# Attention scores as twelve 32-row matmuls per group of four heads, where there were eight 128-row ones with masked q

## The chip, the cores and the metric

The kernel runs on one core of a Trainium2 chip. A core has a matrix engine (TensorE, "PE" in the rows, its weight loads "PEld"), a vector engine (VectorE, "DVE"), an activation engine (ScalarE, "ACT"), GpSimd ("POOL") and SyncE ("SP"), which issues most transfers. Each engine runs its own instruction stream in order; they meet at semaphores. SBUF and PSUM are the on-chip memories; PSUM has eight banks, named bank0 to bank7 here. The metric is the device time of one execution in microseconds (us).

## What is computed

Cross-attention of 8 batches of 100 tokens to a context of 361 rows, width 256, 16 heads of 16 columns, followed by a quantized gated FFN. Cut to what matters here:

```python
def attention(src, dst, mask, Wq, Wk, Wv, Wo, rel_bias):      # src (8,361,256), dst (8,100,256)
    q = (dst @ Wq.T).reshape(B, T_q, H, D_K)                   # H = D_K = 16
    k = (src @ Wk.T).reshape(B, T_k, H, D_K)
    v = (src @ Wv.T).reshape(B, T_k, H, D_K)
    scores = jnp.einsum('bqhd,bkhd->bhqk', q, k)
    bias = rel_bias[:, rp_bucket]                              # by the distance of the positions
    scores = jnp.where(mask, scores + bias[None], -1e9)
    attn = jax.nn.softmax(scores, axis=-1)
    out = jnp.einsum('bhqk,bkhd->bqhd', attn, v).reshape(B, T_q, H * D_K)
    return out @ Wo.T

x = x + attention(ctx, layernorm(x), ...)
x = x + ffn(layernorm(x), w_gate, w_up, w_down)                # 4-bit weights, 16-bit activations
```

## The kernel before

The program has three stages.

**The jobs.** A list `jobs` of PE products is worked off by PE, one PSUM bank each: for each batch two k jobs (L438), three v jobs (L445); before batch 6 four transposes of the normalized tokens (L420); last eight q jobs (L428). ACT copies each result out of its bank (k: L662 and L663, q: L657). For k and q, DVE then makes the low half, the product less its rounded high half (k: L860 and L862, q: L855). Between its k jobs DVE also finds the FFN weights' block scales (`wmax` L806, `wscale` L808), normalizes tokens (L801), rounds the weights (L814, L815) and, after the last k job, fills constants (L841). POOL meanwhile makes the context's low halves (L316), divides and scales the weights (L361, L367) and adds bias and mask (L349). PE reuses a bank only when ACT and DVE are through with it, and the next stage starts only when all q jobs have been copied out by both.

**Attention.** 128 heads in 32 groups of four (`i`). The index `n` counts heads. Banks 0 to 3 hold scores, 4 and 5 transposed probabilities, 6 and 7 outputs. For one head:

- POOL and DVE prepare the group's q once: `select_heads` (L334, POOL, high part) and `mask_low` (L831, DVE, four instructions, low part) write into `qm` a copy of q for each head in which the rows of the other heads are zero.
- PE makes the scores: two matmuls (L466) over 128 rows, 64 rows with k high and 64 with k low, once against q high and once against q low. They run three heads ahead of the transposes.
- DVE adds bias and mask and finds the row's extreme (`biased`, L897, an instruction with a short read of its accumulator behind it), ACT takes the exponential (`exponent`, L688), PE transposes (three, L506), ACT copies the transpose to SBUF (L701), PE multiplies with v (`weigh`, L486; three fp32 products, which stand in the rows as six records).
- For each group DVE inverts the sums (`invert_sums`, L907) and normalizes (`normalize`, L916, two instructions), ACT stages v (`stage_values`, L682), and POOL adds bias and mask in two instructions (`add_mask`, L349).

The heads of the first two groups and of the last two are written out; the rest is a loop on each engine over two groups a turn. PE's order in it is: scores of head n+3, transposes of head n, `weigh` of head n-1. The waits of these steps:

```python
                if not first:

                    pe.wait_ge(z_done, m - 3)
```

`z_done` counts the heads that DVE has taken from their score banks, so the fourth bank gives PE its lead.

**FFN.** After attention PE multiplies with Wo (L553), turns the FFN weights (L538), then gate and up, the activation, and down (L588, L597). POOL scales the last two weight matrices (L367) as soon as its last `add_mask` is issued.

Of the kernel before, what the change touches and what calls it, by code (L numbers as in the profile page):

```python
# [7 lines left out]
ALU = mybir.AluOpType  # L8
ACT = mybir.ActivationFunctionType
# [9 lines left out]
P = 128  # L19
# [5 lines left out]
NH = NI * GH  # L25
KC = DM // P
# [39 lines left out]
def build(nc, x, ctxT, mask, wqT, wkT, wvT, woT, relT, w_gate, w_up, w_down, onehot, hmask, ident, out):  # L66
    rel_row = nc.dram_tensor("rel_row", [H, NREL], F32, kind="Internal")

    with ExitStack() as ctx:
# [22 lines left out]
        hmask_sb = sb("hmask_sb", [P, GH])  # L92
# [4 lines left out]
        wq_sb = region_w[:, 0:2 * KC * DM].rearrange("p (c g m) -> p c g m", c=KC, g=NG)  # L97
# [16 lines left out]
        qh, ql = (region_q[:, m * NI * TQ:(m + 1) * NI * TQ].rearrange("p (i n) -> p i n", i=NI) for m in range(2))  # L114

        kst = region_k[:].rearrange("p (i n) -> p i n", i=NI)
        v_sb = region_v[0:KT, :].rearrange("p (i t h d) -> p i t h d", i=NI, t=NT, h=GH)
        qm = sb("qm", [P, 2, 2, GH, TQ], F32R)
# [49 lines left out]
        qm_high, qm_low, bias_ready, v_ready = sem("qm_high"), sem("qm_low"), sem("bias_ready"), sem("v_ready")  # L168
# [29 lines left out]
        jobs += [("q", g, hf) for hf in range(2) for g in range(NG)]  # L198
# [19 lines left out]
        first_q = jobs.index(("q", NG - 1, 0))  # L218
# [21 lines left out]
        def _(sp):  # L240
            sp.dma_start(wk_sb, wkT.rearrange("(c p) m -> p c m", p=P)).then_inc(loaded["wk"], 16)
            for b in range(B):
# [11 lines left out]
                if b == 5:  # L254
                    sp.dma_start(wq_sb, wqT.rearrange("(c p) g m -> p c g m", p=P)).then_inc(loaded["wq"], 16)
# [30 lines left out]
        def _(pool):  # L286
# [10 lines left out]
            nc.gpsimd.memset(kst[:, :, TK:].bitcast(F32), 0.0).then_inc(fill_done, 1)  # L297
# [29 lines left out]
            def select_heads(g, i):  # L327


                pool.wait_ge(loaded["const"], 64)  # L330

                if not (isinstance(i, int) and i < 2):
                    pool.wait_ge(scores_ready, i * GH - GH)
                nc.gpsimd.tensor_tensor(  # L334
                    qm[:, g % 2, 0], qh[:, bass.ds(i, 1), :].bitcast(F32).to_broadcast([P, GH, TQ]),
                    hmask_sb[:].unsqueeze(2).to_broadcast([P, GH, TQ]), ALU.mult).then_inc(qm_high, 1)

            def add_mask(b, g, i):

                for h in (0, GH // 2):  # L340
                    taken = i * GH - 2 * GH + h + GH // 2
                    if not isinstance(i, int):
                        taken = pool.to_reg(taken)

                    pool.wait_ge(mask_done, 1)

                    if not (isinstance(i, int) and i < 2):
                        pool.wait_ge(z_done, taken)
                    nc.gpsimd.tensor_tensor(  # L349
                        mbias[:, g % 2, h:h + GH // 2], bias_sb[:, g * GH + h:g * GH + h + GH // 2, :],  # L350
                        mask_add[:, bass.ds(b, 1), :].to_broadcast([TQ, GH // 2, TK]), ALU.add).then_inc(bias_ready, 1)
# [23 lines left out]
            for g in range(2):  # L375
                add_mask(0, g, g)

            pool.wait_ge(act_evac, first_q + 1)
            pool.wait_ge(dve_evac, dve_after(first_q))
            for g in range(NG):  # L380
                select_heads(g, g)
                if g >= 2:
                    add_mask(0, g, g)

            pool.wait_ge(act_evac, last_job["q"] + 1)
            pool.wait_ge(dve_evac, dve_after(last_job["q"]))
            with nc.gpsimd.Fori(1, B) as b:
                for g in range(NG):
                    select_heads(g, b * NG + g)
                    add_mask(b, g, b * NG + g)  # L390
# [14 lines left out]
        def _(pe):  # L405
# [48 lines left out]
            def scores(j, m, i, first):  # L454

                bk = bank[j % 4]
                u = (j // GH) % 2
                if j % GH == 0:

                    pe.wait_ge(qm_high, i + 1)  # L460
                    pe.wait_ge(qm_low, i + 1)
                if not first:

                    pe.wait_ge(z_done, m - 3)
# [6 lines left out]
            def weigh(p, j):  # L471


                i = p * 2 + j // GH
# [3 lines left out]
                pe.wait_ge(pt_ready, p * 8 + j + 1)  # L478
                if j % GH == 0:

                    pe.wait_ge(v_ready, i + 1)

                    if not (isinstance(i, int) and i < 2):
                        pe.wait_ge(attn_done, i - 1)
# [6 lines left out]
            def two_steps(p, last):  # L491
                static = isinstance(p, int)
                for j in range(8):
                    if not (last and j + 3 >= 8):
                        m = p * 8 + (j + 3)
                        jj = (j + 3) % 8
                        scores(jj, m, p * 2 + (j + 3) // GH, static and m < 4)
                    n = p * 8 + j
                    bk = bank[4 + j % 2]

                    pe.wait_ge(prob_ready, n + 1)

                    if not (static and n < 2):
                        pe.wait_ge(pt_ready, n - 1)
                    for t in range(NT):
                        mm = nc.tensor.transpose(bk[0:KT, t * TQ:(t + 1) * TQ], prob[:, j % 4, t * KT:(t + 1) * KT],  # L506
                                                 ident_sb[0:TQ, 0:TQ])
                    mm.then_inc(t_ready, 1)
                    if j > 0:
                        weigh(p, j - 1)  # L510
                    elif not (static and p == 0):
                        weigh(p - 1, 7)

# [3 lines left out]
            for m in range(3):  # L517
                scores(m, m, 0, True)
            two_steps(0, False)
            with nc.tensor.Fori(1, NI // 2 - 1) as p:  # L520
                two_steps(p, False)
            two_steps(NI // 2 - 1, True)
            weigh(NI // 2 - 1, 7)


# [103 lines left out]
        def _(act):  # L629
            act.dma_start(wv_sb[:], wvT.rearrange("(c p) m -> p c m", p=P)).then_inc(loaded["wv"], 16)  # L630
            act.dma_start(ident_sb[:], ident).then_inc(loaded["const"], 16)
            act.dma_start(hmask_sb[:], hmask).then_inc(loaded["const"], 16)
# [14 lines left out]
            for n, (kind, a, c) in enumerate(jobs):  # L647
# [8 lines left out]
                elif kind == "q":  # L656
                    ins = nc.scalar.copy(  # L657
                        qh[:].rearrange("p (b g) q -> p b g q", g=NG)[:, c * B // 2:(c + 1) * B // 2, a, :],
                        bk[:, 0:HALF].rearrange("p (b q) -> p b q", q=TQ))
# [17 lines left out]
            def stage_values(i, u):  # L677


                if not (isinstance(i, int) and i < 2):  # L680
                    act.wait_ge(o_ready, i * GH - GH)
                nc.scalar.copy(v_st[:, u].rearrange("p t a (c w) -> p (t a) c w", c=2)[:, :, :, 0:DK],  # L682
                               v_sb[:, bass.ds(i, 1)].rearrange("p i t (a c) d -> p (i t a) c d", c=2)).then_inc(v_ready, 1)

            def exponent(p, j, m):

                act.wait_ge(z_done, m + 1)
                nc.scalar.activation(prob[:, j % 4, 0:TK], prob[:, j % 4, 0:TK], ACT.Exp, bias=nmax[:, j % 4:j % 4 + 1],  # L688
                                     scale=-1.0).then_inc(prob_ready, 1)

            def two_steps(p, last):
                for j in range(8):
                    n = p * 8 + j
                    if not (last and j == 7):
                        exponent(p, (j + 1) % 8, n + 1)

                    act.wait_ge(t_ready, n + 1)
                    if not (isinstance(n, int) and n < 4):

                        act.wait_ge(o_ready, n - 3)  # L700
                    nc.scalar.copy(pT[:, j % 4, :], bank[4 + j % 2][0:KT, 0:NT * TQ]).then_inc(pt_ready, 1)  # L701
                    if j == 1:
                        stage_values(p * 2 + 1, 1)
                    if j == 5 and not last:
                        stage_values(p * 2 + 2, 0)
# [4 lines left out]
            stage_values(0, 0)  # L710
            exponent(0, 0, 0)
            two_steps(0, False)
            with nc.scalar.Fori(1, NI // 2 - 1) as p:
                two_steps(p, False)
# [433 lines left out]
```

## Time and profile before

| | |
|---|---|
| median of 3 runs | 379.47 us (377.44 to 380.92) |
| profiled execution, whole time | 377.93 us |
| its span, first to last instruction | 376.1 us |
| stage of the jobs | 0 to 78.1 us |
| attention, first score matmul to last product with v | 78.1 to 273.9 us |
| Wo and FFN | 273.9 to 376.1 us |
| mean granted TensorE clock | 0.917 |

The profiled time holds 1.83 us beside the span. A busy share is an average over stages with different limits, so the stages are read one at a time.

### The profile page before, as it was taken

How to read it: one execution, taken by the hardware profiler on the slowest of the kernel's cores; microseconds unless marked ns; L12 is line 12 of the kernel's file. 1: busy time of each engine (PE TensorE's matmuls, PEld its weight loads, DVE VectorE, ACT ScalarE, POOL GpSimd, SP SyncE). 2: the span in 40 equal slices, each digit the busy share in tenths (PEclk: the TensorE clock that was granted, in tenths of full speed). 3: DMA queues.
4: the chain of work that ended last, by engine and by line, in shares of the span. 5: the costliest groups of instructions: out<-in, count | busy, mean ns of one | idle time of the engine just before them, and what ended most of it. 6: DMA issues, size and time to landing. Idle time of an engine off the chain costs nothing.

```text
span 376.1 us, 6952 instructions
## 1 busy us (share of the span) xinstructions
PE 303.1 (81%) x2014; PEld 262.3 (70%) x2014; DVE 315.7 (84%) x706; ACT 206.6 (55%) x437; POOL 169.4 (45%) x155
## 2 busy tenths in 40 slices
PE   0299479989999999999999999994995399800494
PEld 0299469568888888888888888883884399700493
DVE  1339997989999999999999999999477656999953
ACT  3189255357666676666766667662512345949201
POOL 1448749346575665756657567575034000000000
PEclk9999687999999999999999999997898589955599
DMA  8985400000000000000000000000000000000002
GB/s 230 304 307 136 112 3 0 0 2 1 3 0 0 0 0 0 0 0 0 0 0 0 0 0 0 0 0 0 0 2 1 0 2 1 0 0 0 0 2 87
DMA packets 6749, 11.20 MB, mean 30 GB/s; under 512 B 563, under 2 KB 4643, under 8 KB 6636
## 3 DMA queue, kind: packets, MB, share of 16 engines
q1 hardware_dynamic: 6096, 10.42, 9.4%
q10 hardware_dynamic: 560, 0.33, 0.3%
q0 software_dynamic: 80, 0.29, 0.3%
q8 instruction: 7, 0.11, 0.1%
q14 instruction: 6, 0.05, 0.0%
HBM read 10.19 MB, written 0.85 MB: 29 GB/s over the span
## 4 chain that ended last, share of the span: by engine, by line
PE 66%; DVE 15%; issue 9%; ACT 4%; POOL 2%; DMA 2%; SPq 0%; DVEq 0%; POOLq 0%; ACTq 0%
PE bank L486 22%; PE bank L466 17%; PE bank L506 11%; PE bank L597 4%; PE bank L588 4%; PE bank L428 3%; PE bank L438 3%; PE bank L445 2%; DMA region_ctx<-in_ctxT 2%; DVE wscale L808 2%; DVE part L1059 1%; DVE wmax L806 1%; DVE region_k L862 1%; DVE region_k L860 1%; DVE region_ctx L1049 1%
## 5 line engine op out<-in xcount | busy, mean ns | idle before, releaser
L688 ACT ACTIVATE region_ctx<-region_ctx,nmax 100x361 f32<-100x361 f32 x128 | 76.4, 597 | 56.5 <-DVE nmax L897 56.5
L349 POOL TENSOR_TENSOR region_ctx<-region_bias,mask_add 100x722 f32<-100x722 f32 x64 | 96.8, 1535 | 0.0
L486 PE MATMUL bank<-region_w,region_x 121*64 121x100 f32 x768 | 94.2, 259 | 0.0
L831 DVE TENSOR_SCALAR qm<-region_q,hmask_sb 128x100 fp32r (+1 forms) x128 | 93.1, 787 | 0.0
L486 PEld LDWEIGHTS bank<-region_w,region_x 121*64 121x64 f32 x768 | 69.2, 137 | 12.6 <-issue 0.4
L466 PE MATMUL bank<-region_k,qm 128*100 (+1 forms) x256 | 73.1, 369 | 1.2 <-ACT region_q L657 1.2
L897 DVE CUSTOM_DVE_ANT_0 region_ctx<-bank,region_ctx 100x361 f32<-100x361 f32 x128 | 63.3, 514 | 7.0 <-PE bank L466 4.5
L506 PE MATMUL bank<-ident_sb,region_ctx 100*121 100x100 f32 x384 | 60.6, 267 | 5.8 <-ACT region_ctx L688 5.8
L506 PEld LDWEIGHTS bank<-ident_sb,region_ctx 100*121 100x121 f32 x384 | 57.7, 186 | 8.2 <-ACT region_ctx L688 6.4
L334 POOL TENSOR_TENSOR qm<-region_q,hmask_sb 128x400 fp32r<-128x400 f32 x32 | 27.3, 854 | 70.9 <-PE bank L466 65.3
L701 ACT COPY region_w<-bank 121x300 f32<-121x300 f32 x128 | 51.1, 400 | 14.6 <-PE bank L506 14.5
L466 PEld LDWEIGHTS bank<-region_k,qm 128*100 128x100 f32 x256 | 32.5, 165 | 17.4 <-ACT region_q L657 1.9
L438 PE MATMUL bank<-region_q 128*128 128x362 f32 x96 | 21.3, 382 | 16.4 <-POOL region_q L316 16.2
L588 PE MATMUL bank<-region_q,region_k 128*128 128x400 f32 x144 | 28.8, 362 | 6.8 <-DVE region_q L1014 6.8
L588 PEld LDWEIGHTS bank<-region_q,region_k 128*128 128x128 f32 x144 | 28.0, 201 | 7.3 <-issue 7.2
L597 PE MATMUL bank<-region_q,region_k 128*128 128x400 f32 x48 | 11.8, 382 | 25.9 <-DVE region_q L1094 25.9
L438 PEld LDWEIGHTS bank<-region_q 128*128 128x128 f32 x96 | 19.4, 231 | 17.4 <-issue 17.4
L401 POOL PARTITION_ALL_REDUCE gmax<-amax x5 | 1.8, 356 | 61.0 <-DVE amax L1030 54.8
L597 PEld LDWEIGHTS bank<-region_q,region_k 128*128 128x128 f32 x48 | 10.1, 217 | 26.3 <-issue 26.3
L907 DVE RECIPROCAL rsum<-bank 128x100 f32<-128x100 f32 x32 | 24.7, 773 | 3.0 <-PE bank L486 3.0
L445 PE MATMUL bank<-region_q 128*121 128x256 f32 x144 | 20.6, 301 | 5.0 <-DVE region_k L862 5.0
L445 PEld LDWEIGHTS bank<-region_q 128*121 128x121 f32 x144 | 20.2, 204 | 5.2 <-issue 5.2
(102 smaller groups left out, 365.2 us busy)
## 6 DMA issues: line engine op xcount, KB each, us to landing
region_ctx<-in_ctxT SPq DMA_DIRECT2D x8, 363.0 KB, 10.8
region_bias<-rel_row SPq DMA_DIRECT2D x1, 2256.2 KB
x_sb<-in_x SPq DMA_DIRECT2D x1, 800.0 KB
out_y<-x_sb SPq DMA_DIRECT2D x4, 200.0 KB
region_ffw<-in_w_gate SPq DMA_DIRECT2D x1, 768.0 KB, 12.9
region_ffw<-in_w_up SPq DMA_DIRECT2D x1, 768.0 KB, 15.0
region_ffw<-in_w_down SPq DMA_DIRECT2D x1, 768.0 KB, 15.0
region_w<-in_wqT SPq DMA_DIRECT2D x1, 512.0 KB, 10.2
```

The source lines that it names most:

```text
L349: nc.gpsimd.tensor_tensor(mbias[:, g % 2, h:h + GH // 2], bias_sb[:, g * GH + h:g * GH + h + GH // 2, :], mask_add[:, bass.ds(b, 1), :].to ...
L438: mm = nc.tensor.matmul(bk[:, 0:TKE], wksplit[:, ws, k, c * P:(c + 1) * P], csplit[:, a % CSLOTS, xs, k, 0:TKE], start=(k == 0 and (ws, xs ...
L445: mm = nc.tensor.matmul(bk[0:KT, 0:DM], csplit[:, a % CSLOTS, xs, k, c * KT:(c + 1) * KT], wvsplit[:, ws, k, :], start=(k == 0 and (ws, xs ...
L466: mm = nc.tensor.matmul(bk[0:TQ, 0:TKE], qm[:, u, part_no, j % GH, :], kst[:, bass.ds(i, 1), :].rearrange("p a n -> p (a n)"), start=(part ...
L486: mm = nc.tensor.matmul(o, v_st[:, u, t, pair, second * HW:(second + 1) * HW], pT[:, j % 4, t * TQ:(t + 1) * TQ], start=(not second and t ...
L506: mm = nc.tensor.transpose(bk[0:KT, t * TQ:(t + 1) * TQ], prob[:, j % 4, t * KT:(t + 1) * KT], ident_sb[0:TQ, 0:TQ])
L588: mm = nc.tensor.matmul(bank_of(r)[:, 0:HALF], wT[:, m, ws, k * FF + fc * P:k * FF + (fc + 1) * P], xq[:, xs, k, hf * HALF:(hf + 1) * HALF ...
L597: mm = nc.tensor.matmul(bank[2 * hf + dm][:, 0:HALF], wT[:, 2, ws, k * DM + dm * P:k * DM + (dm + 1) * P], oq[xs][:, k, hf * HALF:(hf + 1) ...
L688: nc.scalar.activation(prob[:, j % 4, 0:TK], prob[:, j % 4, 0:TK], ACT.Exp, bias=nmax[:, j % 4:j % 4 + 1], scale=-1.0).then_inc(prob_ready, 1)
L701: nc.scalar.copy(pT[:, j % 4, :], bank[4 + j % 2][0:KT, 0:NT * TQ]).then_inc(pt_ready, 1)
L831: ins = nc.vector.tensor_scalar(qm[:, u, 1, h, :], ql[:, bass.ds(i, 1), :].rearrange("p a n -> p (a n)").bitcast(F32), hmask_sb[:, h:h + 1 ...
L897: nc.vector.tensor_tensor_reduce(out=prob[:, j % 4, 0:TK], in0=bank[j % 4][0:TQ, 0:TK], in1=mbias[:, (j // GH) % 2, j % GH, :], scale=-1.0 ...
```

## The change

Scores are now made from tiles of 32 rows, two heads to a tile. k is no longer split over two halves of 64 rows: a k job gives 128 rows of eight heads (a "set"), and `kst` keeps a high and a low copy of them, each from one instruction over 128 partitions. q is kept as `qst`, high and low, and each of these twice: once with the odd heads' rows zeroed, once with the even heads' (`pmask`, a column of ones and zeros by head parity, is multiplied in as the q jobs are copied out). A group is now four heads of the same parity of one set, one in each 32-row tile. A score is the sum of three products (high-high, high-low, low-high as in `PRODUCTS`) over 32 rows, so a group takes 12 matmuls, product by product, and within a product tile by tile, each tile to its own bank. There are four q jobs where there were eight. `select_heads` and `mask_low` are gone. The loops are written out. PE issues all 12 score matmuls of group i+1 in one block, after `weigh(4i+1)`, and waits ahead of it until DVE has taken all four heads of group i.

```diff
-        wq_sb = region_w[:, 0:2 * KC * DM].rearrange("p (c g m) -> p c g m", c=KC, g=NG)
+        wq_sb = region_w[:, 0:KC * DM].rearrange("p (c s m) -> p c s m", c=KC, s=SETS)
...
-        qh, ql = (region_q[:, m * NI * TQ:(m + 1) * NI * TQ].rearrange("p (i n) -> p i n", i=NI) for m in range(2))
+        qst = region_q[:, 0:2 * NI * TQ].rearrange("p (z a b s n) -> p z a b s n", z=2, a=2, b=B, s=SETS)
...
-        jobs += [("q", g, hf) for hf in range(2) for g in range(NG)]
+        jobs += [("q", s, hf) for hf in range(2) for s in range(SETS)]
...
-            def scores(j, m, i, first):
...
-                for part_no in range(2):
-                    mm = nc.tensor.matmul(bk[0:TQ, 0:TKE], qm[:, u, part_no, j % GH, :],
-                                          kst[:, bass.ds(i, 1), :].rearrange("p a n -> p (a n)"),
-                                          start=(part_no == 0), stop=(part_no == 1))
-                mm.then_inc(scores_ready, 1)
+            def scores(i):
...
+                b, st, par = i // NG, i // 2 % SETS, i % 2
+                if i > 0:
+                    pe.wait_ge(z_done, i * GH)
+                for n, (zk, zq) in enumerate(PRODUCTS):
+                    for r in range(GH):
+                        rows = slice(r * 2 * DK, (r + 1) * 2 * DK)
+                        mm = nc.tensor.matmul(bank[r][0:TQ, 0:TKE], qst[rows, zq, par, b, st, :], kst[rows, b * SETS + st, zk, :],
+                                              start=(n == 0), stop=(n == len(PRODUCTS) - 1))
+                        if n == len(PRODUCTS) - 1:
+                            mm.then_inc(scores_ready, 1)
...
+            scores(0)
+            for n in range(NH):
...
+                mm.then_inc(t_ready, 1)
+                if n > 0:
+                    weigh(n - 1)
+                if n % GH == 2 and n // GH + 1 < NI:
+                    scores(n // GH + 1)
...
+                    act.wait_ge(loaded["const"], 64)
+                    for par in range(2):
+                        ins = nc.scalar.activation(qst[:, 0, par, c * B // 2:(c + 1) * B // 2, a, :],
+                                                   bk[:, 0:HALF].rearrange("p (b q) -> p b q", q=TQ), ACT.Copy,
+                                                   scale=pmask_sb[:, par:par + 1])
                 elif kind == "k":
...
-                    nc.scalar.copy(kst[0:64, a * NG + 2 * c, 0:TK], bk[0:64, 0:TK])
-                    ins = nc.scalar.copy(kst[64:P, a * NG + 2 * c + 1, 0:TK], bk[64:P, 0:TK])
+                    ins = nc.scalar.copy(kst[:, a * SETS + c, 0, 0:TK], bk[:, 0:TK])
...
-            def mask_low(i, u):
...
+                    for par in range(2):
+                        high, low = (qst[:, z, par, c * B // 2:(c + 1) * B // 2, a, :] for z in range(2))
+                        ins = nc.vector.scalar_tensor_tensor(
+                            out=low, in0=bk[:, 0:HALF].rearrange("p (b q) -> p b q", q=TQ), scalar=pmask_sb[:, par:par + 1],
+                            in1=high.bitcast(F32), op0=ALU.mult, op1=ALU.subtract)
                 else:
...
+                    high, low = (kst[:, a * SETS + c, z, 0:TK] for z in range(2))
+                    ins = nc.vector.tensor_tensor(low, bk[:, 0:TK], high.bitcast(F32), ALU.subtract)
...
+            for i in range(NI):
+                for j in range(GH):
+                    biased(i * GH + j)
+                    if i > 0 and j == 2:
+                        invert_sums(i - 1)
+                if i > 0:
+                    normalize(i - 1)
```

PE, attention before, from the first scores on (L466 scores, L506 transposes, L486 `weigh`; its six records in the trace are these three instructions):

```order
L466 MATMUL bank<-region_k,qm 100x362 x8
L506 MATMUL bank<-ident_sb,region_ctx 121x100 x3
L466 MATMUL bank<-region_k,qm 100x362 x2
L506 MATMUL bank<-ident_sb,region_ctx 121x100 x3
L486 MATMUL bank<-region_w,region_x 64x100 x3
L466 MATMUL bank<-region_k,qm 100x362 x2
```

PE, the same place now (L439 scores, L477 transposes, L459 `weigh`):

```order
L439 MATMUL bank<-region_k,region_q 100x362 x12
L477 MATMUL bank<-ident_sb,region_ctx 121x100 x6
L459 MATMUL bank<-region_w,region_x 64x100 x3
L477 MATMUL bank<-ident_sb,region_ctx 121x100 x3
L459 MATMUL bank<-region_w,region_x 64x100 x3
L439 MATMUL bank<-region_k,region_q 100x362 x12
```

The scores of a group stand in one block, with no score matmul among the transposes and products of the other heads; the next block follows the third head's transposes.

DVE, a group of the attention stage before (L897 `biased` and its accumulator read, L831 `mask_low`, L907 `invert_sums`, L916 `normalize`; bank0 to bank3 are the scores of four heads):

```order
L831 TENSOR_SCALAR qm<-region_q,hmask_sb 128x100 x4
L897 ISA region_ctx,nmax<-bank0,region_ctx 100x361
L897 ISA nmax 100x1
L907 RECIPROCAL rsum<-bank6 128x100
L897 ISA region_ctx,nmax<-bank1,region_ctx 100x361
L897 ISA nmax 100x1
L916 TENSOR_TENSOR region_xT<-bank6,rsum 32x100 x2
```

DVE, a group now (L835, L845 and L855 are the same three steps):

```order
L835 ISA region_ctx,nmax<-bank2,region_ctx 100x361
L835 ISA nmax 100x1
L845 RECIPROCAL rsum<-bank6 128x100
L835 ISA region_ctx,nmax<-bank3,region_ctx 100x361
L835 ISA nmax 100x1
L855 TENSOR_TENSOR region_xT<-bank6,rsum 32x100 x2
```

`mask_low` is gone, and the reciprocal of the group before now stands ahead of this group's fourth head, where it stood ahead of a head of the next pair.

DVE, the copying out of the q jobs before and now (L855 before, L802 now; banks 5, 6, 7 and 0 hold the first four):

```order
L855 TENSOR_TENSOR region_q<-bank5,region_q 128x4x100
L855 TENSOR_TENSOR region_q<-bank6,region_q 128x4x100
L855 TENSOR_TENSOR region_q<-bank7,region_q 128x4x100
L855 TENSOR_TENSOR region_q<-bank0,region_q 128x4x100
L831 TENSOR_SCALAR qm<-region_q,hmask_sb 128x100 x8
```

```order
L802 SCALAR_TENSOR_TENSOR region_q<-bank5,pmask_sb,region_q 128x4x100 x2
L802 SCALAR_TENSOR_TENSOR region_q<-bank6,pmask_sb,region_q 128x4x100 x2
L802 SCALAR_TENSOR_TENSOR region_q<-bank7,pmask_sb,region_q 128x4x100 x2
L802 SCALAR_TENSOR_TENSOR region_q<-bank0,pmask_sb,region_q 128x4x100 x2
```

Eight instructions in both cases over all of the q jobs, but two to a job now, and no masking between them.

## Rows read from the trace of the kernel before

**Rows 1.** Busy us in a stretch: PE, PEld, DVE, ACT, POOL (x instructions); clock, DMA, GB/s.

```profile
150.00:200.00 50.00, 50.00 (x377) 41.98 (x375) 48.73 (x129) 33.74 (x78) 33.29 (x27) 1.00 0.00 0
```

**Rows 2.** The chain in the middle of attention: start us, us, what.

```profile
90.11 0.66 PE bank L486 x6
90.76 0.50 PE bank L466 x2
91.27 0.30 PE bank L506 x3
```

**Rows 3.** The page, costliest groups: busy us, mean ns of one, idle before.

```profile
L688 ACT ACTIVATE region_ctx<-region_ctx,nmax 100x361 f32<-100x361 f32 x128 | 76.4, 597 | 56.5 <-DVE nmax L897 56.5
...
L831 DVE TENSOR_SCALAR qm<-region_q,hmask_sb 128x100 fp32r (+1 forms) x128 | 93.1, 787 | 0.0
...
L907 DVE RECIPROCAL rsum<-bank 128x100 f32<-128x100 f32 x32 | 24.7, 773 | 3.0 <-PE bank L486 3.0
```

**Rows 4.** The timeline about 251 to 261 us, and L831's durations (ns min/median/max).

```profile
251.26 8.47 DVE L831 TENSOR_SCALAR qm<-region_q,hmask_sb 128x100 fp32r x4
...
253.60 5.51 POOL L367 TENSOR_TENSOR region_ffw<-region_ffw,wscale 128x1536 f32<-128x1536 f32 x2
...
260.86 0.93 PE L506 MATMUL bank<-ident_sb,region_ctx 100*121 100x100 f32 x3 [5.34 <-ACT region_ctx L688]
...
L831 DVE TENSOR_SCALAR qm<-region_q,hmask_sb x128: 256/265/7927, 72.8 to 259.5; 128x100 fp32r x112, 128x100 fp32r<-128x100 f32 x16
```

**Rows 5.** The chain at the end of attention, where no scores are left.

```profile
270.48 0.66 PE bank L486 x6
271.14 0.49 PE bank L506 x3
```

**Rows 6.** The timeline, PE and PEld, 181 to 183 us: start us, us, engine, line.

```profile
181.62 0.25 PEld L466 LDWEIGHTS bank<-region_k,qm 128*100 128x100 f32 x2
...
182.43 0.73 PE L486 MATMUL bank<-region_w,region_x 121*64 121x100 f32 x6
```

**Rows 7.** Single instructions, ns min/median/max: L466's weight loads, L486's matmuls.

```profile
L466 PEld LDWEIGHTS bank<-region_k,qm x256: 162/166/292, 78.1 to 268.5; 128*100 128x100 f32 x128
...
L486 PE MATMUL bank<-region_w,region_x x768: 249/249/429, 81.2 to 273.8; 121*64 121x100 f32 x192
```

**Rows 8.** The timeline where attention starts, 78 to 82 us.

```profile
78.14 1.51 PE L466 MATMUL bank<-region_k,qm 128*100 128x362 f32 x8 [1.24 <-ACT region_q L657]
78.86 0.54 DVE L897 CUSTOM_DVE_ANT_0 region_ctx<-bank,region_ctx 100x361 f32<-100x361 f32 x1 [0.82 <-PE bank L466]
79.44 1.08 ACT L688 ACTIVATE region_ctx<-region_ctx,nmax 100x361 f32<-100x361 f32 x2 [1.57 <-DVE nmax L897]
80.09 0.56 PE L506 MATMUL bank<-ident_sb,region_ctx 100*121 100x100 f32 x3 [0.44 <-ACT region_ctx L688]
80.69 0.41 ACT L701 COPY region_w<-bank 121x300 f32<-121x300 f32 x1 [0.17 <-PE bank L506]
81.22 0.73 PE L486 MATMUL bank<-region_w,region_x 121*64 121x100 f32 x6
```

**Rows 9.** The chain at the end of the jobs: last v jobs, q jobs.

```profile
64.01 2.14 PE bank L445 x18
66.15 10.76 PE bank L428 x32
```

**Rows 10.** DVE in the jobs' stage: the group of L860; then the timeline.

```profile
L860 DVE TENSOR_TENSOR region_k<-bank,region_k 64x361 fp32r<-64x361 f32 x16 | 8.5, 528 | 9.4 <-ACT region_k L663 9.0
...
35.89 5.66 DVE L808 TENSOR_SCALAR wscale<-wmax 128x48 f32<-128x48 f32 x1
...
49.00 3.84 DVE L801 TENSOR_SCALAR region_x<-x_sb,mv,rstd 100x256 f32<-100x256 f32 x4
...
66.63 1.43 DVE L814 TENSOR_SCALAR region_ffw<-region_ffw 128x1536 f32<-128x1536 f32 x1
...
70.73 2.02 DVE L855 TENSOR_TENSOR region_q<-bank,region_q 128x400 fp32r<-128x400 f32 x4
```

More of the change, by code:

```diff
@@ L374, in _ @@
             pool.wait_ge(bias_loaded, 16)
[L375 to L387, printed above, removed]
+            for b in range(B):
                 for g in range(NG):
-                    select_heads(g, b * NG + g)
-                    add_mask(b, g, b * NG + g)
+                    add_mask(b, g)
             scale_weights(1)
@@ L489, in weigh @@
                 mm.then_inc(o_ready, 1)
[L491 to L512, printed above, removed]
             pe.wait_ge(fill_done, FILLS)
             pe.wait_ge(pad_done, 1)
[L517 to L523, printed above, removed]
+            scores(0)
+            for n in range(NH):
+                j = n % 8
+                bk = bank[4 + j % 2]
+                pe.wait_ge(prob_ready, n + 1)
+                if n >= 2:
+                    pe.wait_ge(pt_ready, n - 1)
+                for t in range(NT):
+                    mm = nc.tensor.transpose(bk[0:KT, t * TQ:(t + 1) * TQ], prob[:, j % 4, t * KT:(t + 1) * KT],
+                                             ident_sb[0:TQ, 0:TQ])
+                mm.then_inc(t_ready, 1)
[3 more added lines that the diff above has]
+                    scores(n // GH + 1)
+            weigh(NH - 1)
             def turn_weights(r):
@@ L685, in exponent @@
-            def exponent(p, j, m):
-                act.wait_ge(z_done, m + 1)
-                nc.scalar.activation(prob[:, j % 4, 0:TK], prob[:, j % 4, 0:TK], ACT.Exp, bias=nmax[:, j % 4:j % 4 + 1],
-                                     scale=-1.0).then_inc(prob_ready, 1)
[L691 to L705, printed above, removed]
+                               v_sb[:, i:i + 1].rearrange("p i t (a c) d -> p (i t a) c d", c=2)).then_inc(v_ready, 1)
@@ L708, in _, with exponent @@
+            def exponent(n):
+                j = n % 4
+                act.wait_ge(z_done, n + 1)
+                nc.scalar.activation(prob[:, j, 0:TK], prob[:, j, 0:TK], ACT.Exp, bias=nmax[:, j:j + 1],
+                                     scale=-1.0).then_inc(prob_ready, 1)
             act.wait_ge(fill_done, FILLS)
             act.wait_ge(act_evac, len(jobs))
[L710 to L714, printed above, removed]
@@ L715, in _ @@
-            two_steps(NI // 2 - 1, True)
+            stage_values(0)
+            exponent(0)
+            for n in range(NH):
+                j = n % 8
+                if n + 1 < NH:
+                    exponent(n + 1)
+                act.wait_ge(t_ready, n + 1)
+                if n >= 4:
+                    act.wait_ge(o_ready, n - 3)
+                nc.scalar.copy(pT[:, j % 4, :], bank[4 + j % 2][0:KT, 0:NT * TQ]).then_inc(pt_ready, 1)
+                if n % GH == 1 and n // GH + 1 < NI:
+                    stage_values(n // GH + 1)
@@ L823, in _ @@
                 variance(c)
-            def mask_low(i, u):
-                if not (isinstance(i, int) and i < 2):
-                    dve.wait_ge(scores_ready, i * GH - GH)
-                for h in range(GH):
-                    ins = nc.vector.tensor_scalar(qm[:, u, 1, h, :], ql[:, bass.ds(i, 1), :].rearrange("p a n -> p (a n)").bitcast(F32),
-                                                  hmask_sb[:, h:h + 1], None, ALU.mult)
-                ins.then_inc(qm_low, 1)
             def fill():
@@ L1113 @@
     from concourse.bass_utils import run_bass_kernel_spmd
-    wq = np.asarray(L0_xattn_Wq).T.reshape(DM, NG, 1, GH * DK)
+    order = [st * SH * DK + (2 * r + par) * DK + d
+             for st in range(SETS) for par in range(2) for r in range(GH) for d in range(DK)]
     onehot = np.zeros((NBUCKET, NREL), np.float32)
```

131 lines of the change are left out of this document (42 added, 89 removed).

## The prediction

> **What bounds the kernel now.** I read busy time by stage first, then the chain of waits, then the timeline. In the middle of attention PE is busy for all of 50 us and DVE for 48.7; ACT and POOL have a third to spare [rows 1]. So two engines are at their limit, and taking work from one alone would give nothing. The chain names PE: one head is three pieces, 0.66 for the products with v, 0.50 for the scores, 0.30 for the transposes, 1.46 us in all [rows 2]; a group of four costs 5.85 and the 128 heads some 187 of attention's 195.9 us. DVE's load is mostly `mask_low`: 128 instructions of 787 ns mean, 93.1 us [rows 3]. Its median is only 265 ns and its longest 7927 [rows 4]: the rest is waiting. The longest shows for what: it starts at 251.26 and is over when POOL's two weight multiplications, 253.60 to 259.11, are. PE then stands idle for 5.34 us at 260.86 and comes back at half clock (its three transposes take 0.93 us there, and 0.56 after an idle at full clock [rows 8]).
>
> **Attention: what the two removals give.** `mask_low` goes. DVE's group is then four of L897 at 0.54 [rows 8], a reciprocal of 0.77 [rows 3] and two short products, under 3.6 us, far from a bound. Nothing left on DVE in this stage has the form that waited, so the hole at 251 to 260 us goes as well. Its price is what attention takes beyond its periods: heads at 1.46 for 124 and 1.15 for the last four make 185.6 us, the start 1.95 (78.14 to 80.09) [rows 2, 5, 8], so 195.9 leaves about 8.
>
> The Trainium skill (SBUF — State Buffer, "SBUF: two separate sides") says that the port pair that VectorE and GpSimd share is an exclusive lock, taken by VectorE instructions in a two-port mode or with two SBUF inputs; the 7927 ns instruction agrees, and by this rule an instruction that reads PSUM and one SBUF tensor, like `biased`, waits for nobody. The opposite, a hole that stays, would cost 8 us.
>
> `select_heads` goes from POOL, which has a third to spare: nothing.
>
> **Attention: the new scores.** Without scores a head costs 1.15 us on PE (0.49 + 0.66) [rows 5], so the two matmuls now cost 0.31, 0.155 each. The eight first ones in 1.51 [rows 8] give 0.19 at most; I take 0.165 for one stream of 362 columns. The count rises from 8 to 12 a group. What 12 cost depends on how far matmuls in different 32-row tiles run at once, which no row shows. The bounds:
> - No overlap at all: 12 x 0.165, and a load ahead, 2.1 us.
> - Full overlap of four, three rounds of 0.165: with a load and the change of tile shape 0.7 us.
> - Between them, the pace of loads. Two L466 loads span 0.25 us and one lasts 0.166, so a load of 100 columns follows another after 0.085 [rows 6, 7]. Six L486 matmuls of 0.249 span 0.73, so load and matmul follow at 0.096 or less. Nothing in the trace is quicker. Twelve loads at 0.085 make the last matmul start at 1.02; its stream and a gap of 0.1 (transposes take 0.19 more right behind `weigh`, 0.49 against 0.30, so 0.1 to 0.2) make 1.28 until transposes start.
>
> I take the last, S = 1.28, because it is the quickest pace that rows show, and it needs no more than two tiles streaming at once.
>
> **The price of the block.** All four banks must be taken by DVE before the 12 start, and the lead of three heads is gone: the next group's first head is ready only at the block's end. The steps, from rows 8: the first head's last matmul starts 0.25 after the first load (0.085 and 0.165), DVE at 78.86, so 0.47 from matmul to DVE; 0.58 to ACT; 0.65 to the transposes; from these 0.60 to the copy, and 0.53 from the copy to `weigh`. From the start of a block (time 0): the first head's third matmul is the ninth, at 0.76. DVE 1.23, ACT 1.81, its transposes could start at 2.46. PE meanwhile does the transposes and `weigh` left over from the group before: 1.28 + 1.15 = 2.43. It waits 0.03. Then three more heads' worth, 3 x 1.15, and the next block starts at 5.91. ACT alternates exponentials of 0.60 [rows 3] and copies of 0.41: exponentials start at 1.81, 2.82 and 3.83, which serve transposes at 2.46, 3.61 and 4.76; the fourth, behind the staging of v, serves one that stands behind the next block. The wait for `z_done`: the reciprocal stands ahead of the fourth `biased` and waits for `weigh` of 2.95, so starts at 3.72; the fourth head follows at 4.5 and is taken by 5.1, ahead of 5.91. So neither new wait holds, by 0.03 and 0.8 us.
>
> The sum: scores of group 1 start 5.4 after those of group 0 (the same steps, with little on PE to overlap), then 30 periods of 5.91, then 7.7 for what follows the last block: 190.4, against 195.9. **Attention: -5.5.** The steady part alone is a shade slower than before (5.91 against 5.85); all the gain is the hole.
>
> **The jobs.** Four q jobs of 1.345 fall away (10.76 / 8 [rows 9]): PE is through 5.4 earlier. But the next stage waits for DVE. A k job costs DVE one instruction over 128 partitions where it cost two of 0.53 [rows 10], ACT likewise. I count from the end of the last k job on PE, X = 64.01 before. Its low half is done at X + 1.5; rounding and constants take 4.1 (66.63 to 70.73), then eight q instructions, as many as before, of 2.02 / 4 = 0.5 to 0.56: X + 9.8, and 0.3 to PE's start. Before, it was X + 14.1 (78.14) [rows 8]. That is -4.0. X itself moves earlier: the chain runs over DVE's k pieces from 27 to 54 us, and about ten of 0.53 fall away there, 5.3. Against it, one small `wscale` took 5.66 at 35.89, waiting as `mask_low` did; DVE comes there earlier now and meets other POOL work. Following POOL's list, a scale may be stuck until about 46 and the tokens behind it (done at 52.84 before) until 50. I take X 3.3 earlier by an estimate from this, with 0 and 6 as ends. **Jobs: -7.3** (-4 to -10). ACT copies each q job twice now; it was not in the chain beside the eight q jobs, and two copies of DVE's 0.5 fit into 1.345.
>
> **Wo and FFN** are untouched, 102 us. Written-out loops cost nothing that the jobs' stage, written out as well, shows.
>
> **The sum.** 377.93 - 5.5 - 7.3 = **365.1 us**. The profiled execution lies 1.5 under the median of 379.47, inside its runs' spread, so the same holds of the result within that.
>
> **The rivals.**
> 1. Full overlap. Then the ninth matmul starts at 0.42, the block takes 0.68, PE has to wait for the first head until 2.12, and the period is 5.57: the chain of waits caps the gain. 0.34 x 31 and the ends: 11 less, 354. Against it: loads would have to follow each other at 0.05, of which no row tells. The Trainium skill (TensorE: Matmul & The Clock Gate, "Measured speedup vs the span model") gives this outcome: four row tiles 3.07 times as fast as one after the other, starts 4 ns apart. The same page ("LDWEIGHTS (loading the stationary operand)") says that a load takes its columns over 1.2 GHz whatever the rows, 83 ns for 100, with which the 0.085 agrees, and which speaks for the forecast.
> 2. No overlap, the one that ends slower. The tiles' matmuls stream one after the other: 12 x 0.165 from 0.085 on, a block of 2.15, the first head hidden behind it, and the period is 2.15 + 1.15 + 3.45 = 6.75. 0.84 x 31 and 0.8 at the end: attention +21, with the jobs 377.93 + 21.3 - 7.3 = 392. For it: eight full-height matmuls become twelve of the same length. It decides from a block of about 1.7 us on, where the period passes 6.3 and eats both gains.
> 3. Longer waits around the block. Four semaphore updates, two changes of tile shape, a pace of 0.096: 0.3 a group more than I count gives 5.5 + 4 us back, 375.
>
> **How the numbers follow.** Forecast (358 to 370) 0.48; full overlap 0.20; longer waits (370 to 380) 0.13; no overlap 0.19. The range 352 to 382 leaves out the last. A difference of 1% (3.8 us) is about what a measurement of this kernel can tell. Faster by over 1%, under 375.7: the first two and half of the third, 0.75; within 1%: 0.07; slower: 0.18.
>
> **What would show it.** In the profile after: score matmuls of a block starting 0.085 apart (0.165: rival 2; bunches of four: rival 1); a period of 5.9 between blocks; transposes after the block that wait hardly for ACT; no instruction of some us on DVE at the end of attention and no drop of the clock there; the first score matmul near 71 us. Wrong would be: a period over 6.2, or a first score later than 75.

## The result, and the profile after

The changed kernel takes 474.62 us (median of 10 executions, 472.78 to 475.21) against 378.96 before (10 executions), a ratio of 1.252 with a 95% interval of 1.249 to 1.254. The forecast was 365.1, so the sign is wrong too. The profiled execution has a span of 471.6 us, 95.5 more than before.

The page of the changed kernel: busy us by engine (share of the span) x instructions, then the strips, each digit a fortieth of the span, 11.8 us.

```profile
span 471.6 us, 6022 instructions
PE 404.1 (86%) x2126; PEld 329.5 (70%) x2126; DVE 223.2 (47%) x562; ACT 198.9 (42%) x421; POOL 145.9 (31%) x123
...
PE   0696959999999999999999999999999955980095
...
DVE  1479983333333332334232423242323566599983
...
PEclk9999885555555555555555555555555786995579
```

DVE's load has fallen from 316 to 223 us, as meant. But from the seventh digit on the granted clock is 0.5, TensorE's lower level (1.2 GHz), and it stays there to the end of attention. Before, the same stage ran at 1.00 [rows 1]. The busy times of a stretch, the columns as in rows 1, of the changed kernel:

```profile
160.00:200.00 40.00, 40.00 (x211) 30.72 (x209) 13.14 (x47) 15.43 (x37) 12.08 (x8) 0.50 0.00 1
```

PE is busy for all of it, and still the clock is half: 5.3 matmuls a us (211 in 40), where it did 7.5 before (377 in 50) [rows 1], though a quarter of its matmuls, the scores, now run four at a time. The timeline of PE over one group of four heads in the changed kernel (L439 scores, L477 transposes, L459 products with v; its first row holds the last eight of a block of 12):

```profile
179.69 0.81 PE L439 MATMUL bank<-region_k,region_q 32*100 32x362 f32 x8
180.43 0.93 PE L477 MATMUL bank<-ident_sb,region_ctx 100*121 100x100 f32 x3
181.29 1.26 PE L459 MATMUL bank<-region_w,region_x 121*64 121x100 f32 x6
...
188.64 1.23 PE L439 MATMUL bank<-region_k,region_q 32*100 32x362 f32 x12
189.80 0.93 PE L477 MATMUL bank<-ident_sb,region_ctx 100*121 100x100 f32 x3
```

From one first transpose to the next it is 9.37 us, against 5.85 before. Six L459 records span 1.26 us where they spanned 0.73 [rows 6], three transposes 0.93 where 0.56 [rows 8]: these two are not part of the change, and the clock alone made them longer. They fill 8.2 of the 9.37 us, so most of the loss lies in matmuls that were not touched. The 12 score matmuls, on the other hand, take only 1.16 us up to the transposes. Each lasts 0.50 at this clock (the line's durations, ns min/median/max, below). That alone proves little, since the records of pipelined matmuls overlap; but 12 of the same size in one single tile take 3.93 at this clock (e7 below), so here the four tiles stream at once.

```profile
L439 PE MATMUL bank<-region_k,region_q x384: 497/501/620, 68.8 to 358.1; 32*100 32x362 f32 x192
```

By stages: the first score matmul starts at 68.84 (78.14 before [rows 8]), 9.3 earlier. Attention ends at 369.8, so it takes 301.0 in place of 195.9, 105.1 more. What follows takes 101.8, against 102.2 before. The sum is the 95.5, but for rounding.

Where attention starts, in the timeline of the changed kernel (PE, DVE), TensorE waits 4.11 us for DVE's last q copies and then 1.37 for the first exponential:

```profile
64.87 3.87 DVE L802 SCALAR_TENSOR_TENSOR region_q<-bank,pmask_sb,region_q 128x400 fp32r<-128x400 f32 x7
...
68.84 1.23 PE L439 MATMUL bank<-region_k,region_q 32*100 32x362 f32 x12 [4.11 <-DVE region_q L802]
...
71.45 1.54 PE L477 MATMUL bank<-ident_sb,region_ctx 100*121 100x100 f32 x6 [1.37 <-ACT region_ctx L652]
```

Two stretches around the start, with the columns of rows 1: the clock falls between them, while TensorE does nothing.

```profile
63.00:67.00 4.00, 1.73 (x6) 0.65 (x4) 3.89 (x10) 2.67 (x6) 1.14 (x1) 1.00 0.00 0
68.00:72.00 4.00, 1.78 (x15) 1.29 (x15) 2.52 (x9) 1.08 (x2) 0.64 (x1) 0.50 0.00 0
```

So two questions: did the new matmuls pull the clock down, or did the idle ahead of them, and why does the clock not come back in 300 us of a busy engine? Before, it fell too in the hole at 251 to 260 us and was back by 266.

### The profile page after: what moved, and what is told of

Same layout as the page of the kernel before. It is cut to its first block, busy times and chain, and to the rows that moved or that the text cites. A ratio compares the mean times of both kernels' runs of the same rounds, so it can differ in the third digit from the quotient of the medians.

```text
span 471.6 us, 6022 instructions
## 1 busy us (share of the span) xinstructions
PE 404.1 (86%) x2126; PEld 329.5 (70%) x2126; DVE 223.2 (47%) x562; ACT 198.9 (42%) x421; POOL 145.9 (31%) x123
## 4 chain that ended last, share of the span: by engine, by line
PE 73%; DVE 13%; issue 6%; ACT 3%; POOL 1%; DMA 1%; SPq 0%; DVEq 0%; POOLq 0%; ACTq 0%
PE bank L459 32%; PE bank L477 23%; PE bank L439 8%; PE bank L549 3%; PE bank L558 3%; DVE wscale L764 2%; DMA region_ctx<-in_ctxT 1%; PE bank L414 1%; DVE part L985 1%; DVE wmax L762 1%; PE bank L421 1%; DVE region_ctx L975 1%; DVE region_k L808 1%; DVE part L949 1%; DVE region_q L802 1%
## 5 line engine op out<-in xcount | busy, mean ns | idle before, releaser
L459 PE MATMUL bank<-region_w,region_x 121*64 121x100 f32 x768 | 161.3, 383 | 0.0
L338 POOL TENSOR_TENSOR region_ctx<-region_bias,mask_add 100x722 f32<-100x722 f32 x64 | 99.4, 1556 | 192.1 <-DVE nmax L835 192.1
L459 PEld LDWEIGHTS bank<-region_w,region_x 121*64 121x64 f32 x768 | 122.3, 222 | 22.3 <-issue 22.2
L477 PE MATMUL bank<-ident_sb,region_ctx 100*121 100x100 f32 x384 | 118.8, 447 | 1.4 <-ACT region_ctx L652 1.4
L835 DVE CUSTOM_DVE_ANT_0 region_ctx<-bank,region_ctx 100x361 f32<-100x361 f32 x128 | 61.2, 516 | 116.7 <-PE bank L439 116.7
L477 PEld LDWEIGHTS bank<-ident_sb,region_ctx 100*121 100x121 f32 x384 | 87.5, 310 | 38.4 <-issue 28.9
L845 DVE RECIPROCAL rsum<-bank 128x100 f32<-128x100 f32 x32 | 25.0, 782 | 83.8 <-PE bank L459 83.8
L439 PE MATMUL bank<-region_k,region_q 32*100 32x362 f32 x384 | 39.4, 539 | 4.1 <-DVE region_q L802 4.1
L414 PE MATMUL bank<-region_q 128*128 128x362 f32 x96 | 19.0, 351 | 16.1 <-POOL region_q L316 16.1
L439 PEld LDWEIGHTS bank<-region_k,region_q 32*100 32x100 f32 x384 | 22.5, 267 | 12.4 <-issue 12.1
L316 POOL TENSOR_TENSOR region_q<-region_ctx,region_q 128x726 fp32r<-128x726 f32 x8 | 12.8, 1602 | 16.1 <-issue 12.0
L855 DVE TENSOR_TENSOR region_xT<-bank,rsum 32x100 f32<-32x100 f32 x64 | 16.3, 255 | 1.4
```

The source lines that it names most:

```text
L338: nc.gpsimd.tensor_tensor(mbias[:, g % 2, h:h + GH // 2], bias_sb[:, head:head + GH - 1:2, :], mask_add[:, b:b + 1, :].to_broadcast([TQ, G ...
L414: mm = nc.tensor.matmul(bk[:, 0:TKE], wksplit[:, ws, k, c * P:(c + 1) * P], csplit[:, a % CSLOTS, xs, k, 0:TKE], start=(k == 0 and (ws, xs ...
L439: mm = nc.tensor.matmul(bank[r][0:TQ, 0:TKE], qst[rows, zq, par, b, st, :], kst[rows, b * SETS + st, zk, :], start=(n == 0), stop=(n == le ...
L459: mm = nc.tensor.matmul(o, v_st[:, u, t, pair, second * HW:(second + 1) * HW], pT[:, j % 4, t * TQ:(t + 1) * TQ], start=(not second and t ...
L835: nc.vector.tensor_tensor_reduce(out=prob[:, j % 4, 0:TK], in0=bank[j % 4][0:TQ, 0:TK], in1=mbias[:, (j // GH) % 2, j % GH, :], scale=-1.0 ...
L845: nc.vector.reciprocal(rsum[:, u, :], bank[6 + u][:, 0:TQ]).then_inc(rsum_done, 1)
```

## The experiments

Theory A was that 32-row matmuls, or the block of them, hold the clock down at all times. Theory B was that the stage runs at either clock and keeps the one with which it starts. A start at half clock is called cold here. e1 to e3 and e5 to e8 are single executions, and e10 shows how much one execution can hide.

**e1: filler ahead of attention.** Edit to the changed kernel:

```diff
+            pe.wait_ge(loaded["wo"], 16)
+            pe.wait_ge(act_evac, len(jobs) - 4)
+            for _ in range(WARM):                       # WARM = 5
+                nc.tensor.matmul(bank[2][:, 0:512], ident_sb[:], wo_sb[:].rearrange("p c m -> p (c m)"), start=True, stop=True)
             pe.wait_ge(act_evac, len(jobs))
             pe.wait_ge(dve_evac, dve_after(len(jobs) - 1))
```

> The changed kernel with five fp32 products of 512 columns (into a bank that nobody reads then) while TensorE waits for the last q copies, about 4.3 us at full clock. Theory A (32-row matmuls, or what the block makes of TensorE's time, hold the clock down all the time): the clock falls in attention all the same, near 475 us. Theory B (the clock falls only because TensorE idles 4.1 us at 64.7, and stays where it was put): it stays at full clock and attention shrinks to about 180 us, total near 360.

Measured: 352.53 us, 26 under the kernel before on the same chip (378.65) and 122 under the changed one, by means of five products whose results nobody reads. PE in e1's timeline (L431 filler, L444 scores, L482 transposes, L464 products with v), at the start, then one period in the middle:

```profile
66.03 4.46 PE L431 MATMUL bank<-wo_sb,ident_sb 128*128 128x512 f32 x10
70.41 0.75 PE L444 MATMUL bank<-region_k,region_q 32*100 32x362 f32 x12
72.56 1.05 PE L482 MATMUL bank<-ident_sb,region_ctx 100*121 100x100 f32 x6 [1.40 <-ACT region_ctx L657]
...
153.49 0.75 PE L444 MATMUL bank<-region_k,region_q 32*100 32x362 f32 x12
154.17 0.56 PE L482 MATMUL bank<-ident_sb,region_ctx 100*121 100x100 f32 x3
154.66 0.73 PE L464 MATMUL bank<-region_w,region_x 121*64 121x100 f32 x6
155.62 0.56 PE L482 MATMUL bank<-ident_sb,region_ctx 100*121 100x100 f32 x3 [0.23 <-ACT region_ctx L657]
...
159.06 0.74 PE L444 MATMUL bank<-region_k,region_q 32*100 32x362 f32 x12
```

The period, from one block of scores to the next, is 5.57 us (153.49 to 159.06), the block is over after 0.68, and the first head's transposes start after 2.13 with an idle ahead of them: the numbers of rival 1, full overlap. The granted clock of e1's stretches is 1.00:

```profile
150.00:200.00 50.00, 48.03 (x432) 37.16 (x432) 28.04 (x100) 33.38 (x81) 27.24 (x18) 1.00 0.01 1
```

Theory B holds this far, A falls: the same stage with the same matmuls can keep a full clock.

**e2 and e3: all rows, and few rows without overlap.** Both start cold, as the changed kernel does, and both change the computation: e2's scores are sums over four heads, e3 gives each head the first tile's. In neither can the 12 matmuls of a block share the array.

```diff
-                        rows = slice(r * 2 * DK, (r + 1) * 2 * DK)
+                        rows = slice(0, P)          # e2; e3: slice(0, 2 * DK)
```

> The changed kernel with all 128 rows in each of the 12 score matmuls (the scores are then sums over four heads, so this changes the computation). They can no longer stream at once. Theory A: the clock rises, the period is 6.75 us and the total about 388, faster than the changed kernel although its matmuls take longer. Theory B: still half clock, a period of 12 us, about 555.

> The changed kernel with the first 32 rows in each of the 12 score matmuls (every head gets the first tile's scores, a changed computation), so that they stream one after the other and stay short. Theory A1 (what counts for the clock is how much of the time TensorE streams): full clock, about 388 us, as with 128 rows. Theory A2 (what counts is how many rows of the array work): half clock, about 555 us.

Measured: 388.00 us for e2 and 558.44 for e3. Ahead of 80 us both have the same timeline to 0.15 us and the same half clock; here are both from 82 on, e2 first.

```profile
82.00:150.00 68.00, 68.00 (x501) 58.34 (x500) 32.67 (x115) 39.40 (x96) 31.79 (x21) 1.00 0.00 1
```

```profile
82.00:150.00 68.00, 68.00 (x274) 54.96 (x274) 18.20 (x64) 23.79 (x54) 18.15 (x12) 0.50 0.00 1
```

The two kernels differ in nothing but the rows of the score matmuls. PE's columns, gaps and busy time are the same up to the point at which one gets the clock back. e2 got the clock back at 81 us, e3 not by the end of attention at 456. So the rows of the array that a matmul uses bear on whether the clock rises here, and the time in which PE streams doesn't decide it. The kernel with four times the arithmetic in its scores is 170 us faster. Theory B had expected 555 for e2. As I had written it, a stage that keeps whatever clock it has, it is wrong for a stage with full-height scores; only the stages with 32-row ones stayed at half clock.

**e4: the hole at 251 us, in the kernel before.**

```diff
+            pool.wait_ge(z_done, NH)
             scale_weights(1)
```

> The kernel before, with POOL's last two weight multiplications held back until VectorE has taken the last score. If the 7.9 us instruction of mask_low at 251 us waited for them, it goes, the fall of the clock behind it too, and the time drops by 7 to 8 us to about 371. If something else made it wait (leaving the loop), 379.

Measured: 369.30 us, a ratio to before of 0.979 (0.972 to 0.985). The longest of `mask_low`'s instructions, ns min/median/max in e4, against 7927 [rows 4]:

```profile
L832 DVE TENSOR_SCALAR qm<-region_q,hmask_sb x128: 256/270/1610, 73.2 to 253.6; 128x100 fp32r x112, 128x100 fp32r<-128x100 f32 x16
```

The granted clock stays at 1.00 from 240 to 270 us. The hole was POOL's weight multiplications, and was worth 8 to 9 us.

**e5: one burst in mid-stage.** The changed kernel, cold, with twelve products of 212 columns ahead of the transposes of head 40 (the wait for the head's probabilities stands behind them now):

```diff
+                if n == 40:
+                    for _ in range(12):
+                        nc.tensor.matmul(bk[:, NT * TQ:512], ident_sb[:], wo_sb[:, 0, 0:512 - NT * TQ], start=True, stop=True)
                 pe.wait_ge(prob_ready, n + 1)
```

> The changed kernel, cold start and all, with twelve fp32 products of 212 columns over 128 rows ahead of the transposes of head 40, once; 0.7 us each at half clock. If the attention stage can run at either clock and keeps the one it has (theory B), the clock rises there, the 22 groups behind it take 5.6 us and not 9.4, and the total is near 400. If the stage itself pulls the clock down (theory A), it falls back: near 482.

Measured: 395.93 us. Before and behind the burst, same columns:

```profile
72.00:166.00 94.00, 93.07 (x476) 72.34 (x477) 31.31 (x113) 39.49 (x92) 31.62 (x21) 0.50 0.00 1
168.00:300.00 132.00, 124.96 (x1097) 98.11 (x1096) 73.15 (x249) 82.69 (x197) 65.53 (x44) 1.00 0.01 1
```

The same instructions in one execution, 94 us at half clock and then, behind 5.4 us of filler, at full clock to the end of attention at 294 us and a little beyond: the stage has two steady states.

**e6: a little in every group.** One such product in each group, none ahead of attention.

```diff
+                if n % GH == 0:
+                    nc.tensor.matmul(bk[:, NT * TQ:512], ident_sb[:], wo_sb[:, 0, 0:512 - NT * TQ], start=True, stop=True)
                 pe.wait_ge(prob_ready, n + 1)
```

> The changed kernel with one such product per group of four heads, ahead of its first transposes, where TensorE at full clock would wait 0.4 us anyway, and no filler ahead of attention. If a little more work over all rows is enough to lift the clock, it rises in the first groups and the total is 355 to 365. If not, each group costs 0.7 us more at half clock: 497.

Measured: 359.37 us. The start is cold, and the clock is back some 13 us after the first scores:

```profile
69.00:82.00 13.00, 11.62 (x61) 8.84 (x61) 4.15 (x16) 4.83 (x11) 4.50 (x3) 0.51 0.01 1
84.00:150.00 66.00, 66.00 (x590) 52.40 (x587) 36.93 (x132) 43.71 (x106) 35.42 (x24) 1.00 0.01 1
```

One full-height product of 212 columns a group lifts the clock here, in a stage that without it stayed at half for 300 us.

**e7: e3's matmuls with e1's filler.** To e1's edit is added:

```diff
-                        rows = slice(r * 2 * DK, (r + 1) * 2 * DK)
+                        rows = slice(0, 2 * DK)
```

> The kernel of e3 (the first 32 rows in each of the 12 score matmuls, one after the other; a changed computation) with the filler of e1 ahead of attention. If 32-row work can hold a full clock that it could not raise, it stays: period 6.75 us, about 390. If holding it too wants rows, it falls and the total is 560. Theory B expects the first.

Measured: 557.02 us. Here I was wrong. Two stretches of e7, ahead of the fall and behind it:

```profile
66.00:75.00 9.00, 8.07 (x35) 4.76 (x33) 5.58 (x15) 3.52 (x8) 1.70 (x2) 1.00 0.00 0
82.00:150.00 68.00, 68.00 (x274) 54.88 (x274) 17.39 (x60) 22.71 (x52) 17.15 (x12) 0.50 0.00 1
```

The clock was full for the first 5.6 us of attention and then fell: the block of group 0 is at full clock, that of group 1 at half. It did not come back. PE's timeline of e7:

```profile
70.27 2.21 PE L444 MATMUL bank<-region_k,region_q 32*100 32x362 f32 x12
...
76.66 3.93 PE L444 MATMUL bank<-region_k,region_q 32*100 32x362 f32 x12
```

In this execution a stage with 32-row matmuls one after another didn't hold the full clock that it was given, where e1 with four at once did. But PE also idles 0.91 us behind the first block, and two of e10's six executions, with e1's own program, came out near the time of half clock. So e7 may have met the same bad start; what it shows beyond e3 is little, and whether serial 32-row matmuls pull a full clock down in mid-stage wasn't tried. The pair of blocks does price the overlap: 12 matmuls span 2.21 us in one tile and 0.75 in four tiles (e1) at full clock, 3.93 and 1.23 at half.

**e8: less filler.**

```diff
-WARM = 5
+WARM = 2
```

> e1 with two filler products in place of five: TensorE idles some 2.4 us ahead of attention. If the idle of 4.1 us was what lowered the clock, half of it leaves it up in most executions: about 351. Otherwise 475.

Measured: 471.98 us. PE's timeline of e8 at the start of attention:

```profile
69.52 0.74 PE L444 MATMUL bank<-region_k,region_q 32*100 32x362 f32 x12 [1.93 <-issue]
71.64 1.27 PE L482 MATMUL bank<-ident_sb,region_ctx 100*121 100x100 f32 x6 [1.37 <-ACT region_ctx L657]
72.83 1.26 PE L464 MATMUL bank<-region_w,region_x 121*64 121x100 f32 x6
```

PE idles 1.93 us ahead of the first scores, and the block still runs at full clock (0.74). Behind the idle of 1.37 the six products with v take 1.26, the time at half clock. So the fall doesn't take 4.1 us of idle in one piece: here it came behind 1.9 and 1.4. In e1 it didn't come behind 1.4 alone. But each is one execution, and e10 below shows both outcomes with the longer filler, so how much filler is enough isn't shown.

**e9 and e10: the timed versions.** e9 has e1's filler with `WARM = 4` and e6's product in every group; e10 is e1 again, with five products.

> The changed kernel with four filler products ahead of attention and one of 212 columns per group: the two means together, for a version that beats both kernels and does not hang on the clock's phase. Full clock all through attention, a period of 5.6 us, about 352 us in all executions, 7% under the kernel before. If the start may still fall cold, single executions of 359.

> e1 again, timed: five filler products ahead of attention alone. 352.5 in all executions if the filler is enough by itself; single executions near 470 if it depends on where the fall of the clock finds it.

Measured: e9 355.23 us (353.59 to 355.84 in six executions), a ratio to before of 0.938 (0.934 to 0.941). e10 took 350.92 to 353.43 in four executions, a ratio of 0.930 (0.926 to 0.935) over those, and 474.8 in the other two, whose mean clock was 0.634. One program, two times, some 122 us apart. Of the long ones only time and mean clock are on record; both are those of the changed kernel (474.6 and 0.63), which was that slow in every execution. e9 is the version to keep: some 3 us slower than e10's fast four, and at a mean clock of 0.926 or more in all six. Six executions alone wouldn't prove it, but e6 shows why it should last: with a product in every group even a cold start recovers.

## Why the prediction was wrong

**The step that failed** is "What bounds the kernel now" carried over to the new kernel: every duration of attention was taken at full clock, since the rows of before showed 1.00 there, and no rival was about the clock. I had in hand that PE comes back from an idle of 5.34 us at half clock [rows 4], and had worked out a wait of PE ahead of attention myself: q jobs done at X + 7.5 (X + 2.14 + 5.4) and scores from X + 10.1 on. The two together were the warning. At full clock nearly the same kernel takes 352.5 us (e1), at half clock 474.6; the difference of 122 us is four times the width of the range. The sum itself, at full clock, was 13 us too long, most of it in the term for the block: with rival 1's block it gave 354.

Point by point:

- *The block of 12 at 0.085 a load, 1.28 us*: wrong. Full overlap, 0.68 at full clock (e1), 1.16 at half. The Trainium skill (TensorE: Matmul & The Clock Gate, "Measured speedup vs the span model") gave this outcome as 3.07 times, and the trace agrees: 0.68 us against 2.05 for 12 full-height ones one after another (e2) is 3.0 times. Loads of different tiles go ahead at once, which no row of before could show. I had given this 0.20, since I took the pace of loads to one place for a floor. The term was 0.6 us too long.
- *The period*: 5.91 forecast, 5.57 in e1, exactly rival 1's number; the chain of waits caps it as worked out.
- *No overlap*: e2 prices it, with full-height matmuls that can't share the array. PE's timeline of e2 at full clock, one group and the next block:

```profile
105.59 2.21 PE L439 MATMUL bank<-region_k,region_q 128*100 128x362 f32 x12
107.64 0.46 PE L477 MATMUL bank<-ident_sb,region_ctx 100*121 100x100 f32 x3
...
112.16 2.20 PE L439 MATMUL bank<-region_k,region_q 128*100 128x362 f32 x12
```

  The block is over after 2.05 (2.15 forecast) and the period is 6.57 (6.75 forecast), with a total of 388 for 392, some 14 us at half clock included. The first transposes behind the block take 0.39 up to the next products, where the others take 0.49.
- *Neither new wait holds*: right at half clock, where PE waits for ACT only ahead of the first head. At full clock the shorter block leaves a wait of 0.24 a group in e1 (7.2 us in 30), as rival 1 had it. The wait for `z_done` never holds.
- *The hole goes, 8 us*: right, 8 to 9 by e4.
- *The jobs, -7.3*: first score at 68.84, -9.3. The stuck `wscale` was right: it took 8.3 us, to 45.3, where I had 46. X came 7 earlier and not 3.3. The clock was full at 50 to 67 us where before it was half at 54 to 61; PE was busy for 6.75 of those 7 us, so full clock saves some 3.4 there by an estimate, nearly all of the difference. Why it stayed up there wasn't tried.
- *Rival 3* (375) didn't come; *rival 2* (392), which was to be the slower side, is a faster kernel than the changed one.

**What the runs show in place of that step.** Attention has two steady states. DVE's work on q leaves TensorE with nothing to do for 4.1 us, the clock falls, and at half clock the stage of the changed kernel doesn't get it back, though PE is busy without a gap. Shown: a filler ahead of the stage (e1, four of e10's six) or within it (e5, e6) gives full clock, and all of the time back where it stands ahead; full-height score matmuls get the clock back by themselves (e2), 32-row ones don't, neither four at once (the changed kernel) nor one after another (e3). The transposes over 100 rows and the products with v over 121, which fill most of the stage, were not enough to get it back either. Not shown: what exactly is counted, why one start keeps the clock and the next doesn't, and whether four tiles at once hold the clock better than one (e1 against e7, an execution each).

The Trainium skill (TensorE: Matmul & The Clock Gate, "What's actually happening") says that activity releases the throttle and that the throttled state is the default. The rows agree in part: the clock fell behind some 3 us without a matmul (at 67.6 us) and rose during e5's burst. But it stayed at 0.50 in a stretch whose row reads 40.00 of 40 us busy, so a busy row of the profile is not what the page calls activity.

At full clock the gain of the change comes to 26 us: 7.7 ahead of attention (78.14 to 70.41 in e1), 16.1 in attention (195.9 to 179.8) and 1.6 behind it. Of attention's 16, 31 periods of 0.28 are 9; the other 7 are the hole's, nearly (8 to 9 by e4).

## What to carry to other kernels

A change that makes matmuls smaller, or an engine ahead of them slower for some us, can cost the clock, and then every matmul of the stage pays, also those that were not touched: look at the granted clock of the stage first, then at the idle ahead of it, and compare the durations of untouched matmuls. Where a stage turns out to have two states, a few full-height products into a spare bank, best where TensorE would wait anyway, are cheap (some 3 us of 355 here); time several executions, since one alone may show either state. And a busy share of 100% on TensorE says nothing about the clock.

## What was not expected of the hardware

- Loads of 100 columns into four 32-row tiles and matmuls on them go at once: 12 loads with 12 matmuls of 362 columns in 0.68 us at full clock (e1), 1.16 at half, where 12 full-height ones take 2.05 at full (e2).
- The same instructions ran 94 us at half clock and some 126 us at full in one execution (e5), and one program took 350.9 us in one execution and 474.8 in another (e10).
- Two small elementwise instructions on VectorE waited until GpSimd ran out of work, and not only for one of its instructions: `mask_low` at 251 us before, and one of `wscale`, whose shortest took 0.19 us and which took 8.3 here, with GpSimd's work back to back from 36.6 to 45.3 (the changed kernel's timeline of DVE):

```profile
36.99 8.31 DVE L764 TENSOR_SCALAR wscale<-wmax 128x48 f32<-128x48 f32 x1
```
